# Experts two by two in the last stage of a graph layer on one core

## The edit

The experts are worked as 16 doubles. A double's two first layers stand side by side as 128 columns and its two second layers one above the other as 128 rows, so a pair is a tile and a double: 25 + 16 - 1 = 40 pairs in ten groups. Each place's expert is spread over all partitions (`expert_at`); VectorE zeroes the hidden units of the wrong expert with it before the second product, and a second product with a one-hot mask and the bias in three bf16 parts adds the right bias. The copy of `inv_i` stands earlier in VectorE's order. The steps at which stores wait for first-layer groups are other ones; `LEAD` stays 10.

```diff
-NPAIR = NT + X - 1
+SUP = X // 2
+NPAIR = NT + SUP - 1
-OUT_AT = {0: 6, 2: 7, 4: 8, 7: 9, 9: 10, 12: 11, 14: 12, 17: 13, 19: 14}
+OUT_AT = {0: 5, 3: 6, 6: 7, 10: 8, 13: 9, 16: 10}
+SPREAD_BANKS = (0, 1, 2, 3, 5, 0, 1)
...
             def load_w1(g):
-                    s.copy(f_w[:, g % 2, f, :], w1_flat[:, ds(experts[f] * (KD * H), KD * H)]).then_inc(f_w1, 1)
+                    s.copy(f_w[:, g % 2, f, :], w1_sb[:, ds(experts[f] * (KD * P), KD * P)]).then_inc(f_w1, 1)
...
-            for g in range(2):
-                experts[g] = load_w1(g)
+            experts[0] = load_w1(0)
+            for c, bank in enumerate(SPREAD_BANKS):
+                n = min(FT, NT - FT * c) * P
+                act.wait_ge(pairs_done, c + 2)
+                s.copy(expert_at[:, FT * P * c:FT * P * c + n], ps[bank][:, 0:n]).then_inc(experts_copied, 1)
+            experts[1] = load_w1(1)
             keep_turned(0)
...
-                    s.activation(f_hts[0:H, g % 2, f, :], ps[4 + g % 2][0:H, f * P:(f + 1) * P], ACT.Relu,
+                    s.activation(f_hts[:, g % 2, f, :], ps[4 + g % 2][:, f * P:(f + 1) * P], ACT.Relu,
...
+                pe.wait_ge(pairs_spread, 2)
+                for c, bank in enumerate(SPREAD_BANKS):
+                    if bank in SPREAD_BANKS[0:c]:
+                        pe.wait_ge(experts_copied, SPREAD_BANKS.index(bank) + 1)
+                    for t in range(FT * c, min(FT * c + FT, NT)):
+                        ins = t_.matmul(ps[bank][:, t % FT * P:(t % FT + 1) * P], expert_b[:, t:t + 1].to_broadcast([P, P]), identb[:, :],
+                                        start=True, stop=True)
+                    ins.then_inc(pairs_done, 1)
...
-                            ins = t_.matmul(ps[4 + g % 2][0:H, f * P:(f + 1) * P], f_w[:, g % 2, f, k * H:(k + 1) * H],
+                            ins = t_.matmul(ps[4 + g % 2][:, f * P:(f + 1) * P], f_w[:, g % 2, f, k * P:(k + 1) * P],
                                             xts[:, ds(tiles[f] * D + k * P, P)], start=k == 0, stop=k == KD - 1)
...
                 def outer(g, experts):
                     for f in range(FT):
-                        pe.wait_ge(f_relu, FT * g + f + 1)
+                        pe.wait_ge(f_masked, 2 * (FT * g + f) + 2)
                         if g >= 2:
-                            pe.wait_ge(f_read, FT * (g - 2) + f // 2 * 2 + 2)
-                        t_.matmul(ps[g % 2 * 2 + f // 2][:, f % 2 * D:(f % 2 + 1) * D], f_hts[:, g % 2, f, :],
-                                  w2_sb[:, ds(experts[f] * D, D)], start=True, stop=True).then_inc(f_out, 1)
+                            pe.wait_ge(f_y, FT * (g - 2) + f // 2 * 2 + 2)
+                        place = ps[g % 2 * 2 + f // 2][:, f % 2 * D:(f % 2 + 1) * D]
+                        t_.matmul(place, f_hts[:, g % 2, f, :], w2_sb[:, ds(experts[f] * D, D)], start=True, stop=False)
+                        t_.matmul(place, hot_rows[:, g % 2, f, :], b2_parts, start=False, stop=True).then_inc(f_out, 1)
...
+                v.wait_ge(ranked, 4)
+                inv_at = o.mark(d.tensor_scalar(inv_f, ps[3][:, NT:2 * NT], float(P), None, ALU.mult))
+                v.wait_ge(o.sem, inv_at)
+                d.tensor_tensor(inv_i[:, :], inv_f, ps[3][:, 0:NT], ALU.add).then_inc(inv_ready, 1)
+                at = floor_of_tiles(full, last_of, at)
...
+                at = o.mark(d.tensor_tensor(behind, seg_end.unsqueeze(1).to_broadcast([P, NT, X]),
+                                            place_no.unsqueeze(2).to_broadcast([P, NT, X]), ALU.is_le))
...
+                at = o.mark(d.tensor_reduce(expert_f, behind, AX.X, ALU.add))
+                v.wait_ge(o.sem, at)
+                d.tensor_scalar(expert_b, expert_f, 1.0, None, ALU.add).then_inc(pairs_spread, 1)
...
-                        d.tensor_scalar(picked[:, f, :], ps[g % 2 * 2 + f // 2][:, f % 2 * D:(f % 2 + 1) * D], limit[:, p:p + 1], 0.0,
-                                        ALU.min, ALU.max).then_inc(f_read, 1)
-                                d.tensor_tensor(place, place, picked[:, f - 1 + j, :], ALU.add).then_inc(f_y, 1)
+                def mask(g, f, tiles):
+                    p = FT * g + f
+                    of_tile = ds(tiles[f] * P, P)
+                    d.tensor_scalar(hot_rows[:, g % 2, f, :], expert_at[0:PARTS, of_tile], row_of[:, p:p + 1], None, ALU.is_equal).then_inc(f_masked, 1)
+                    v.wait_ge(f_relu, p + 1)
+                    d.scalar_tensor_tensor(f_hts[:, g % 2, f, :], expert_at[:, of_tile], unit_of[:, p:p + 1], f_hts[:, g % 2, f, :],
+                                           ALU.is_equal, ALU.mult).then_inc(f_masked, 1)
+
+                def keep(g, f, tiles):
+                    p = FT * g + f
+                    place = token_flat[:, ds(tiles[f] * ROW + D, D)]
+                    v.wait_ge(f_out, FT * g + f // 2 * 2 + 2)
+                    v.wait_ge(f_y, p) if p > 0 else None
+                    d.scalar_tensor_tensor(place, ps[g % 2 * 2 + f // 2][:, f % 2 * D:(f % 2 + 1) * D], 0.0, place,
+                                           ALU.max, ALU.add).then_inc(f_y, 1)
+
+                before_these = None
+                for g in range(NG + 1):
+                    tiles = row_values(v, pair_i[0:1, 1, FT * g:FT * (g + 1)], NT - 1, CLAMPED) if g < NG else None
                     for f in range(FT):
+                        if g < NG:
+                            mask(g, f, tiles)
+                        if g > 0:
+                            keep(g - 1, f, before_these)
+                    before_these = tiles
```

More of the change, by code:

```diff
@@ L50 @@
 STEP = {q: t for t, q in enumerate(STARTS)}
-NPAIR = NT + X - 1
-BIG = 3.0e38
+SUP = X // 2
+NPAIR = NT + SUP - 1
 GROUPS, GT = 5, NT // 5
@@ L67 @@
 FT = 4
-OUT_AT = {0: 6, 2: 7, 4: 8, 7: 9, 9: 10, 12: 11, 14: 12, 17: 13, 19: 14}
+OUT_AT = {0: 5, 3: 6, 6: 7, 10: 8, 13: 9, 16: 10}
+LEAD = 10
 HOT_PARTS = ((0, 12), (12, 20), (20, NT))
-LEAD = 10
+PARTS = 3 * X
+SPREAD_BANKS = (0, 1, 2, 3, 5, 0, 1)
 ROW = 2 * D + 1
@@ L132, in gps_layer @@
 def gps_layer(nc, x, src_t, type_in, dst_t, dst_rows, basis, comp, loop_w, h_bias, ln_gamma, ln_beta,
-              w_qk, b_qk, w_v, b_v, bn_gamma, bn_beta, router_w, router_b, w1_t, b1_t, w2_t, relation_of,
+              w_qk, b_qk, w_v, b_v, bn_gamma, bn_beta, router_w, router_b, w1_t, b1_t, w2_t, b2_t, relation_of,
               group_mask, out):
@@ L363, in gps_layer @@
         hot_built = sem("hot_built")
-        inverted = sem("inverted")
+        experts_copied = sem("experts_copied")
         inv_ready = sem("inv_ready")
@@ L376, in gps_layer @@
         f_y = sem("f_y")
-        f_read = sem("f_read")
+        f_masked = sem("f_masked")
         f_due = sem("f_due")
@@ L395, in gps_layer @@
         edge_i = sb("edge_i", [P, 1], I32)
-        full = rel[:, 3 * X:4 * X]
-        split = rel[:, 4 * X:5 * X]
-        pair_end = rel[:, 5 * X:6 * X]
+        full = rel[:, 3 * X:3 * X + SUP]
+        split = rel[:, 4 * X:4 * X + SUP]
+        pair_end = rel[:, 5 * X:5 * X + SUP]
         pos_f = rel[:, 6 * X:6 * X + NT]
@@ L402, in gps_layer @@
         lo_b = rel[:, 9 * X:9 * X + NT].bitcast(BF16)[:, 0:NT]
[L403 to L408, removed]
+        passed = wts_flat[:, 0:2 * SUP].rearrange("p (c e) -> p c e", e=SUP)
+        facts = cols[:, 0:3]
+        at = 2 * SUP
+        spread = wts_flat[:, at:at + 3 * NPAIR].rearrange("p (c j) -> p c j", j=NPAIR)
+        at += 3 * NPAIR
+        unit_of = wts_flat[:, at:at + NPAIR]
+        at += NPAIR
+        row_of = wts_flat[0:PARTS, at:at + NPAIR]
+        at += NPAIR
+        inv_f = wts_flat[:, at:at + NT]
+        at += NT
+        ends = wts_flat[:, at:at + NT]
+        at += NT
+        place_no = wts_flat[:, at:at + NT]
+        at += NT
+        expert_f = wts_flat[:, at:at + NT]
+        at += NT
+        expert_b = wts_flat[:, at:at + NT].bitcast(BF16)[:, 0:NT]
+        at += NT
+        behind = wts_flat[:, at:at + NT * X].rearrange("p (t e) -> p t e", e=X)
+        assert at + NT * X <= B * ETAB
         inv_i = sb("inv_i", [P, NT], I32)
         out_i = sb("out_i", [P, NT], I32)
-        ends = wts_flat[:, 4 * X + 6 * NPAIR + NT:4 * X + 6 * NPAIR + 2 * NT]
         pair_i = sb("pair_i", [1, 2, NPAIR], I32)
@@ L414, in gps_layer @@
         at = 0
[L415 to L420, removed]
+        w1_sb = acc_raw[:, at:at + SUP * KD * P]
+        at += SUP * KD * P
+        w2_sb = acc_raw[:, at:at + SUP * D]
+        at += SUP * D
+        units = acc_raw[:, at:at + SUP + 3]
+        b1_sb = units[:, 0:SUP]
+        half_col = units[:, SUP:SUP + 1]
+        even_col = units[:, SUP + 1:SUP + 2]
+        next_col = units[:, SUP + 2:SUP + 3]
+        at += SUP + 3
+        b2_raw = acc_raw[0:PARTS, at:at + D]
+        at += D
+        b2_parts = acc_raw[0:PARTS, at:at + D // 2].bitcast(BF16)
+        at += D // 2
+        expert_at = acc_raw[:, at:at + NT * P // 2].bitcast(BF16)
+        at += NT * P // 2
```

(129 more changed lines are left out.)

## What the kernel has to compute

```python
def _L0_ffn_ref(x, router_w, router_b, W1, b1, W2, b2):    # x: layer norm of the node rows, 3125 x 256
    logits = xf @ router_w.T + router_b                     # 32 experts
    idx = jnp.argmax(logits, axis=-1)
    h = relu(einsum('nd,ndh->nh', xf, W1[idx]) + b1[idx])   # hidden width 64
    out = einsum('nh,nhd->nd', h, W2[idx]) + b2[idx]
    return relu(out)                                        # the caller returns x + this
```

## Where the time went without the edit

| what | value |
| --- | --- |
| time of the profiled execution | 622.7 us |
| its span in the profile | 620.9 us |
| granted TensorE clock, mean of the core | 0.954 |
| PE, DVE, ACT, POOL busy in 566 to 602 us (36.0 us) | 35.79, 28.52, 17.56, 19.28 us |
| granted clock in 536 to 566, 566 to 602, 602 to 621 us | 0.83, 1.00, 0.65 |
| DVE additions to the tiles (L1741), 56 in all | mean 422 ns |

### Its profile

How to read it: one execution, slowest core, us unless ns; L and a number is a source line. 1 busy time by engine, 2 the same in 40 slices (tenths; PEclk the granted TensorE clock), 3 DMA queues, 4 the chain that set the end, 5 groups by cost and what they waited for, 6 DMA issues and landing times.

```text
span 620.9 us, 10670 instructions
## 1 busy us (share of the span) xinstructions
PE 532.4 (86%) x3188; PEld 434.7 (70%) x3189; DVE 376.5 (61%) x1406; ACT 204.3 (33%) x411; POOL 431.0 (69%) x448
## 2 busy tenths in 40 slices
PE   0669998998899877899999999999999992489990
PEld 0568896887667665777787778787878761378880
DVE  6899786444333344655656566666666666526882
ACT  6675503100033001123434243424242440155430
POOL 6777777777777777777777777777777730474662
PEclk9979999999999988999999999999999996599995
DMA  8984333333333354334454445444454539473221
GB/s 277 268 257 135 103 105 99 102 102 99 105 105 101 103 164 136 102 112 149 131 158 140 145 135 153 144 142 144 141 152 133 150 94 267 112 211 111 78 87 40
DMA packets 41363, 85.24 MB, mean 137 GB/s; under 512 B 10794, under 2 KB 23019, under 8 KB 41108
## 3 DMA queue, kind: packets, MB, share of 16 engines
q0 software_dynamic: 21920, 60.90, 33.8%
q1 hardware_dynamic: 18372, 22.95, 11.9%
q10 hardware_dynamic: 1008, 0.65, 0.3%
HBM read 71.66 MB, written 12.81 MB: 136 GB/s over the span
## 4 chain that ended last, share of the span: by engine, by line
PE 61%; POOL 11%; DVE 10%; DMA 8%; issue 6%; ACT 1%; DVEq 0%; POOLq 0%; ACTq 0%
PE ps L935 24%; PE ps L997 12%; PE ps L986 7%; POOL gath L592 6%; DMA gath<-xn_d,src_i 5%; POOL both L639 3%; PE ps L1212 3%; PE ps L1203 3%; PE ps L963 2%; POOL acc_raw L592 2%; PE ps L952 2%; PE ps L1020 1%; PE ps L973 1%; DVE raw_stats L1320 1%; PE ps L896 1%
## 5 line engine op out<-in xcount | busy, mean ns | idle before, releaser
L592 POOL DMA_INDIRECT gath<-xn_d,src_i x263 | 253.1, 962 | 80.2 <-issue 67.4
L935 PE MATMUL ps<-wmat,gath 128*128 128x80 f32 (+1 forms) x1052 | 155.3, 287 | 14.7 <-DMA gath<-xn_d,src_i 13.9
L935 PEld LDWEIGHTS ps<-wmat,gath 128*128 128x128 f32 x1052 | 139.2, 194 | 33.2 <-DMA gath<-xn_d,src_i 20.1
L1390 DVE TENSOR_TENSOR wmat<-hit,wts 128x576 f32<-128x576 f32 (+1 forms) x98 | 62.2, 634 | 131.1 <-PE ps L935 130.9
L592 POOL DMA_INDIRECT acc_raw<-xn_d,src_i x96 | 95.4, 993 | 29.3 <-issue 21.3
L1415 DVE TENSOR_TENSOR acc_raw<-acc_raw,ps 128x144 f32 (+1 forms) x392 | 88.6, 267 | 41.7 <-PE ps L935 40.0
L935 PE MATMUL ps<-wmat,acc_raw 128*128 128x144 f32 x512 | 75.8, 292 | 7.5 <-DMA acc_raw<-xn_d,src_i 3.4
L935 PEld LDWEIGHTS ps<-wmat,acc_raw 128*128 128x128 f32 x512 | 68.4, 190 | 15.3 <-issue 8.1
L997 PE MATMUL ps<-wk_et,acc_raw 128*128 128x256 f32 (+1 forms) x200 | 52.2, 384 | 0.6 <-DVE acc_raw L1415 0.6
L997 PE MATMUL ps<-wq_wv,acc_raw 128*128 128x256 f32 (+1 forms) x200 | 52.1, 384 | 0.0
L639 POOL DMA_INDIRECT both<-rows_d,inv_i x25 | 24.1, 963 | 38.1 <-DVE inv_i L1690 30.8
(11 more groups left out here) (232 smaller groups left out, 723.1 us busy)
## 6 DMA issues: line engine op xcount, KB each, us to landing
rows_d<-both SPq DMA_DIRECT2D x24, 256.0 KB, 2.4
gath<-xn_d,src_i POOLq DMA_INDIRECT x263, 2.8
both<-in_x SPq DMA_DIRECT2D x24, 128.0 KB, 3.3
both<-in_x SPq DMA_DIRECT2D x4, 640.0 KB, 9.7
xn_d<-both SPq DMA_DIRECT2D x4, 640.0 KB
acc_raw<-in_w_t SPq DMA_DIRECT2D x1, 2080.0 KB
acc_raw<-in_w_t SPq DMA_DIRECT2D x1, 2048.0 KB, 7.4
acc_raw<-xn_d,src_i POOLq DMA_INDIRECT x96, 2.8
```

The costliest lines, as they stand in the source:

```text
L592: g.indirect_dma_start(place_of(n), None, table, bass.IndirectOffsetOnAxis(ap=src_i[:, n:n + 1], axis=0)).then_inc(done, 16)
L935: ins = t_.matmul(ps_edge[quarter][:, m * w:(m + 1) * w], place_of(n)[:, m * P:(m + 1) * P], wmat_tiles[:, k, 0:w], start=k == pair[0], st ...
L1390: d.tensor_tensor(made, hit[:, :, 0:width(q)].unsqueeze(2).to_broadcast([P, w, B, width(q)]), wts[:, :, cut].rearrange("p b t -> p t b").u ...
```

## Timing with the edit

The edit saved 1.6% of the run time.

The changed kernel takes 613.63 us (median of four runs, 612.1 to 614.5) where the kernel before takes 623.3 us (four runs, 623.14 to 624.23) beside it: a ratio of 0.9835, with a 95% interval from 0.9815 to 0.9855. In the profiles the span fell from 620.9 to 611.1 us.

The account below looks back on a forecast made before the run. TensorE was taken to set the pace in the expert stage, VectorE nearly limiting. Ten groups and the last nine stores put the last store out at 602.6 us, 9.7 us earlier; with an unchanged tail, 613.7 us, range 607 to 620.

Parts of the forecast that it names:

- Size of a round: Expert stage at the end: one first-layer and one second-layer group together take 4.3 us; fourteen groups become ten.
- The first part: First-layer products on TensorE: they stream the same 128 columns, so a group stays at 1.9 us.
- The second layer: Second-layer products on TensorE: a short bias product per pair is added, raising a group from 1.92 to 2.4 us.
- The tenth first-layer group: Expert stage on TensorE: this group ends near 590.6 us and frees the last nine stores.
- nearly limiting: VectorE in the expert stage: two masks and one fused addition replace two passes, about 1 us a pair.
- The prediction's way to a slower kernel: Expert stage: ring of waits, rounds of 6.5 us or more, late start costing 5 us; about 626 us, slower given 0.06.
- Later start: Ahead of the expert products: copies and sums put the first group at 548.5 us; gathers finish about 2 us later.
- The last full tiles: Turning after the last gathers: at 568.2 us instead of 566.58 us.
- the other step that failed: Stores at the end: last nine freed near 590.6 us, 1.01 us plus 0.3 us each, out at 602.6 us.
- Sum and tail: End of the kernel: last store out 9.7 us earlier than 612.34 us, with the tail behind it unchanged.

## Afterwards

### Why the prediction was right, and where two of its steps failed

**Cause.** The change shortens the last stage because ten groups of pairs replace fourteen on TensorE and VectorE. With the kernel before given the list of 40 pairs and the new store steps, and nothing else of the change (each pair then does the work of one expert only), the time was 610.71 us against 624.06 us; with 16 empty pairs put back into the changed kernel it was 625.11 us. The new store steps are in both of these kernels, so they are not the gain by themselves: the count of groups makes and unmakes it.

**Size of a round.** The prediction said that first-layer products cost the same with 128 weight columns, and that a round grows from 3.81 to 4.3 us. The first part held: 1.79 us a group in the chain, 1.89 us before. The second layer was mis-sized: with its bias product a group took 2.17 us, not 2.4 us, and a round (one group of each layer) 3.97 us. The tenth first-layer group ended at 589.17 us, not at 590.6 us.

**VectorE.** The prediction priced its two masks and the fused addition at about 1 us a pair and called it nearly limiting. The three means add up to 1.03 us (262 + 345 + 418 ns), but they overlap, and within a group a pair took 0.76 us (additions starting at 582.49, 583.25 and 584.01 us). TensorE was busy for 20.89 of the 20.90 us from 568 us on, and VectorE for 15.56 us. The prediction's way to a slower kernel, masks, copies and second-layer products that wait for each other in a ring with rounds of 6.5 us or more, did not appear.

**Later start: a step that failed.** The prediction put the end of the first group of first-layer products at 548.5 us and the gathers' end 2 us later than before. The group ended at 545.91 us, and GpSimd was done with the last gather at 565.33 us against 565.04 us. Three things account for that. The list for the gathers, which the prediction had only slightly earlier, was ready 1.23 us sooner, so the stall of the eleventh gather, 1.33 us instead of 0.30 us, was nearly made up for. ScalarE's seven copies of the expert spread, priced at 0.59 us each (4.1 us), took 3.20 us in a row. And TensorE's clock counted for more: before, the first group ran at a granted clock of 0.50 and took 3.68 us; after, the products of the spread came just ahead of it, the clock was 0.94 and it took 2.05 us. With 25 such products added to the kernel before, the group took 1.98 us, so filled time ahead of it does raise the clock. That kernel then took 629.54 us in its one run, against 624.06 us: TensorE, done early, waited for tiles and fell back to 0.51. The page "TensorE: Matmul & The Clock Gate" of the Trainium skill describes this in its section "HAM oscillation — how this bites in real kernels": a wait for data drops the clock, and the next stretch of work starts slow. That run agrees: behind waits of 1.73, 0.83 and 1.58 us the next second-layer group took 3.61 us, where the kernel before, at a clock of 0.98 to 1.00, has 1.99 us:

```profile
551.91 1.99 PE L1212 MATMUL ps<-acc_raw,gath 65*128 x8
```

The last full tiles were still turned at 568.01 us, as predicted (568.2 us), but by another route: they landed 5.05 us behind the start of the last of their gathers, where it had been 3.88 us before. Why they landed later stays open. It need not be the doubles: in the kernel before with the 25 products added, the same landing took 4.80 us, and in the changed kernel with 16 empty pairs, 4.21 us.

**Stores: the other step that failed.** The prediction had the tenth first-layer group free the last nine stores at 590.6 us. When that group ended, GpSimd was still at earlier stores; it had issued them without a pause since 575.54 us, one every 1.30 us on average. The waits that cost time were the first two, 1.98 us ahead of the first store and 2.81 us ahead of the fourth. The ninth store from the end started at 591.21 us all the same, so the sum came out. With all these waits taken away the kernel took 610.46 us, not 613.63 us, and from first gather to last store 65.09 us instead of 69.99 us. So the store queue on GpSimd sets the end after the change, and its late start keeps back about 5 us: VectorE's last addition came 14.8 us earlier, the last store 9.8 us.

**Sum and tail.** Predicted was 9.7 us off the end with an unchanged tail. The prediction's own terms (590.6 us and nine stores of 1.31 us) give 602.4 us for the last store, not its 602.6 us. Measured were 9.8 us in the profile (last store out at 612.34, then at 602.51 us) and tails of 8.56 and 8.59 us. The total is closer than its terms, and so close an agreement is luck: the rounds that were priced too long and the delay of the gathers that did not come were made up for by the late landing and the store queue.

### What to carry to other kernels

When a change shortens the engine that sets the pace, look for the queue behind it that runs at a fixed rate, and count it from the moment it can start: here GpSimd's stores, one every 1.30 us, took over, and waits for first-layer groups held them back. A product group's duration read from a stretch at half clock is not a price for the changed kernel; ask what the engine does just ahead of it, and whether it will keep busy after it. Durations of neighbouring instructions on one engine overlap, so a pace is better read from start to start.

### What the runs showed of the hardware

- An indirect store or gather of 128 rows occupied GpSimd for 0.94 to 0.97 us in most cases, and the next followed 0.30 us later. The page "Perfetto Trace Analysis" of the Trainium skill says in "DMA Instruction — SWDGE (GPSIMD)" that this interval ends when the descriptors are written, not when the data has moved. The trace agrees: gathers landed 3.2 to 5.1 us behind their start in the two kernels, and the span went on for 8.6 us behind the last store.
- TensorE's weights of 128 columns cost nothing beside 64 when 128 columns are streamed: 1.95 us for a group of 16 records, 1.96 us before. The first line is after, the second before:

```profile
579.29 1.95 PE L1246 MATMUL ps<-acc_raw,gath 128*128 x16
```

```profile
576.99 1.96 PE L1203 MATMUL ps<-acc_raw,gath 128*64 x16
```

- In the kernel before with 25 products added, TensorE stood at full granted clock for 4 us with 2.96 us busy and for another 7 us with 3.90 us busy, and then fell to 0.51 for the next 7 us, though it was busy throughout those.
